# Three up tiles kept on chip, gate integers and half of the products on GpSimd, and a reordered start and end of the attention part

## What was changed

- Up tiles 6, 7 and 8 are kept (6 and part of 7 in WORK, the rest of 7 in XQ, 8 in the buffers of the sigmoid); ScalarE copies all 18 blocks out. Only tiles 0 to 5 are computed again. The product stage goes through the tiles in ORDER.
- All gate integers move to GpSimd (before: VectorE took 9 half tiles, ScalarE the rest).
- In the product stage GpSimd multiplies the half tiles with p = 1; VectorE the others, and it rounds three half tiles that ScalarE rounded. The product is stored as int32, not float32.
- The late maxima are spread by a TensorE transpose, two VectorE operations and a TensorE matmul.
- At the end of the attention part: the last normalisation is halved between ScalarE and VectorE, the last transpose comes behind the maximum of x, tile 0 of x is split in two halves, and GpSimd begins the late weights only after the second tile of x is split.
- At its beginning: batches of the first normalisation are (6, 10), (10, 13), (13, NCH); VectorE takes the mix products of group 1 from ScalarE; the first weight products, weight_low and the means move in the order.

```diff
-KEPT = 2
+KEPT = (6, 7, 8)
+AGAIN = (0, 1, 2, 3, 4, 5)
+ORDER = (8, 7, 0, 6, 1, 2, 3, 4, 5)
+AHEAD_ON_DVE = (0, 1, 3)
-WARM = (8, 8, 6, 7, 12)
+WARM = (8, 8, 6, 7, 12, 9)
...
+        def product_units():
+            parts = [[(0, 0, 3), (1, 3, 6)] for _ in ORDER]
+            parts[0] = [(0, 0, 1), (1, 1, 2), (0, 2, 3), (1, 3, 6)]
+            parts[-1] = [(0, 0, 3), (1, 3, 4), (0, 4, 5), (1, 5, 6)]
...
+        def on_pool(n):
+            _, p, a, b, j = PRODUCTS[n]
+            return p == 1 and b - a == 3
...
@@ block.gpsimd
-            pool.wait_ge(S["x_scale"], 1)
+            pool.wait_ge(S["xl"], 3)
             for n in range(1, 3):
                 weight_integers(n)
                 weight_products(n)
...
-            total(1, 1, 2)
-            total(2, 2, 4)
-            total(3, 4, 5)
+            def gate_integers(n, p, a, b, j):
+                if n >= 4:
+                    pool.wait_ge(S["g2_ready"], n - 3)
+                nc.gpsimd.tensor_scalar(gq[n % 4][:, 0:(b - a) * FT], gate(j, a, b), col("gate_factor"), None, ALU.mult
+                                        ).then_inc(S["gq_ready"], 1)
+            def gate_times_up(n, p, a, b, j):
+                pool.wait_ge(*quantised(n))
+                pool.wait_ge(S["uq_ready"], n + 1)
+                nc.gpsimd.tensor_tensor(gate(j, a, b).bitcast(I32), g2q[p][:, 0:(b - a) * FT], uq[p][:, 0:(b - a) * FT],
+                                        ALU.mult).then_inc(S["o_pool"], 1)
...
@@ block.tensor
+            def spread_maxima(n, a, b):
+                k = b - a
+                pe.wait_ge(S["loc"], n + 1)
+                nc.tensor.transpose(PSUM[0:k, MAX_BANKS[n], 0:P], amax[:, a:b], ident[:]).then_inc(S["xrow"], 1)
+                pe.wait_ge(S["xdiag"], n + 1)
+                nc.tensor.matmul(PSUM[:, MAX_BANKS[n], P:P + k], ones[0:k, :], xdiag[0:k, 0:k], start=True, stop=True).then_inc(S["xall"], 1)
...
+            spread_maxima(0, 0, 3)
+            t2(NALL - 1)
             warm_up(WARM[2], ident, DECAY_BANK)
             pe.wait_ge(S["xq_ready"], NALL)
             loop(pe, NF, gate_step)
...
+            def up_free(j, m):
+                t = AGAIN.index(j)
+                if t == 0:
+                    pe.wait_ge(S["u_kept"], M * 2 + m + 1)
+                    if m == 3:
+                        spread_maxima(2, 2, 4)
+                else:
+                    pe.wait_ge(S["uq_ready"], unit_of(AGAIN[t - 1], m) + 1)
+            for j in AGAIN:
+                product(j, wuT, S["d_psum"], up_free)
...
@@ block.scalar
+            sigmoid(*GATES[0])
+            for unit in GATES:
+                n, p, a, b, j = unit
+                if n + 1 < len(GATES):
+                    sigmoid(*GATES[n + 1])
+                sigmoid_integers(*unit)
+                if j == KEPT[1]:
+                    keep(j, 2 * p, 4 * p + 2)
+                elif j in KEPT:
+                    keep(j, a, b)
...
+            def factors(n, p, a, b, j):
+                if n >= 2:
+                    act.wait_ge(*multiplied(n - 2))
+                if not ahead_on_dve(n):
+                    nc.scalar.activation(g2q[p][:, 0:(b - a) * FT], gate(j, a, b), ACT.Copy,
+                                         scale=col("g2_factor")).then_inc(S["g2q_act"], 1)
+                if j in AGAIN:
+                    act.wait_ge(S["d_psum"], M * AGAIN.index(j) + b)
+                else:
+                    act.wait_ge(S["u_kept"], M * KEPT.index(j) + b)
...
@@ block.vector
+            dve.wait_ge(S["xi"], 2)
+            for h in range(CH):
...
+                nc.vector.tensor_copy(hi, whole).then_inc(S["xh"], 1)
+                dve.wait_ge(S["xh"], h + 1)
+                nc.vector.tensor_tensor(lo, whole, hi, ALU.subtract).then_inc(S["xl"], 1)
...
-            integers_ahead(*first_units()[3], 0)
...
+            for unit in PRODUCTS:
+                n = unit[0]
+                if not on_pool(n):
+                    gate_times_up(*unit)
+                if n + 2 < NU and ahead_on_dve(n + 2):
+                    integers_of_product(*PRODUCTS[n + 2])
+                if n:
+                    o_max(*PRODUCTS[n - 1])
+            o_max(*PRODUCTS[-1])
```

More of the change, by code:

```diff
@@ L156, in fused_block @@
         U = 3 * FT // 2
[L158 to L163, removed]
+        gq = [WORK[:, k * U:(k + 1) * U].bitcast(I16) for k in range(4)]
+        sq = [WORK[:, (4 + k) * U:(5 + k) * U].bitcast(U16) for k in range(2)]
+        sg = [WORK[:, 6 * U:8 * U], WT[:, 0:2 * HID]]
+        kept6 = WORK[:, 8 * U:8 * U + M * FT].rearrange("p (m t) -> p m t", m=M)
+        kept7a = WORK[:, 8 * U + M * FT:8 * U + (M + 2) * FT].rearrange("p (m t) -> p m t", m=2)
+        kept7b = XQ[:, KEPT[0] * 4 * C:(KEPT[0] + 2) * 4 * C].rearrange("p (m t) -> p m t", m=M - 2)
+        kept8 = [s.rearrange("p (m t) -> p m t", m=3) for s in sg]
+        g2q = [WORK[:, 0:U].bitcast(I16), WORK[:, 2 * U:4 * U].bitcast(I32)]
+        uq = [WORK[:, U:2 * U].bitcast(I16), WORK[:, 4 * U:6 * U].bitcast(I32)]
         OU = M * CT // 2
@@ L259, in last_units, with ahead_on_dve, nth, multiplied @@
             return [(n, 0, 0, 3), (n + 1, 1, 3, 4), (n + 2, 0, 4, 5), (n + 3, 1, 5, 6)]
+        GATES = [(*unit, 0) for unit in first_units()] + [(*unit, j) for j in range(1, NF) for unit in units(j, 2)]
+        def product_units():
+            parts = [[(0, 0, 3), (1, 3, 6)] for _ in ORDER]
+            parts[0] = [(0, 0, 1), (1, 1, 2), (0, 2, 3), (1, 3, 6)]
+            parts[-1] = [(0, 0, 3), (1, 3, 4), (0, 4, 5), (1, 5, 6)]
+            flat = [(p, a, b, j) for j, part in zip(ORDER, parts) for p, a, b in part]
+            return [(n, *unit) for n, unit in enumerate(flat)]
+        PRODUCTS = product_units()
+        def on_pool(n):
+            _, p, a, b, j = PRODUCTS[n]
+            return p == 1 and b - a == 3
+        def ahead_on_dve(n):
+            _, p, a, b, j = PRODUCTS[n]
+            return p == 0 and b - a == 3 and j in AHEAD_ON_DVE
+        def nth(n, kind):
+            return sum(kind(k) for k in range(n + 1))
+        def multiplied(n):
+            return (S["o_pool"], nth(n, on_pool)) if on_pool(n) else (S["o_dve"], n + 1 - nth(n, on_pool))
+        def quantised(n):
+            return (S["g2q_dve"], nth(n, ahead_on_dve)) if ahead_on_dve(n) else (S["g2q_act"], n + 1 - nth(n, ahead_on_dve))
+        def unit_of(j, m):
+            return next(n for n, p, a, b, t in PRODUCTS if t == j and a <= m < b)
+        def kept(j, a, b):
+            if j == KEPT[0]:
+                return [kept6[:, a:b, :]]
+            if j == KEPT[2]:
+                return [kept8[a // 3][:, a % 3:a % 3 + b - a, :]]
+            return [t for t in (kept7a[:, a:min(b, 2), :] if a < 2 else None, kept7b[:, max(a, 2) - 2:b - 2, :] if b > 2 else None)
+                    if t is not None]
         SCALARS = ("x_step", "x_recip", "gate_unit", "gate_step", "gate_factor",
@@ L464, in _ @@
                 weight_products(n)
[L466 to L471, removed]
-            total(1, 1, 2)
-            total(2, 2, 4)
-            total(3, 4, 5)
+            def gate_integers(n, p, a, b, j):
[8 more added lines that the diff above has]
+                                        ALU.mult).then_inc(S["o_pool"], 1)
+            for k in range(4):
+                pool.wait_ge(S[f"h2_out{k}"], 16 * len(range(k, NALL, 4)))
+            pool.wait_ge(S["scal"], 1)
+            for unit in GATES:
+                gate_integers(*unit)
+            for unit in PRODUCTS:
+                if on_pool(unit[0]):
+                    gate_times_up(*unit)
         @block.tensor
@@ L619, in _ @@
             wo(NV - 1)
-            for c in range(NV - 4, NALL):
+            for c in range(NV - 4, NALL - 1):
                 t2(c)
@@ L633, in product @@
                         for k, (a, b) in enumerate(PAIRS):
+                            if done is S["g_psum"] and m == 0 and not later(j) and k < 2:
+                                pe.wait_ge(S["xl" if k else "xh"], ih + 1)
                             last = nc.tensor.matmul(PSUM[:, m, :], wT[a][:, ih, m * P:(m + 1) * P],
@@ L666, in _ @@
                 last.then_inc(S["prep_t"], 1)
+            spread_maxima(1, 1, 2)
             def up_max_free(j, m):
-                if later(j):
+                if isinstance(j, int) and j > KEPT[0]:
+                    pe.wait_ge(S["u_kept"], M * (j - 1 - KEPT[0]) + m + 1)
+                elif later(j):
                     if m % 3 == 0:
@@ L676, in up_max_free @@
                     pe.wait_ge(S["g_sb"], M * (NF - 1) + m + 1)
[L678 to L692, removed]
-                else:
-                    with pe.Fori(a, b) as j:
-                        product(j, wuT, S["d_psum"], lambda j, m: up_free(j, m, before))
+            loop(pe, KEPT[0] + 1, lambda j: product(j, wuT, S["u_psum"], up_max_free))
+            for j in KEPT[1:]:
+                product(j, wuT, S["u_psum"], up_max_free)
+            def up_free(j, m):
```

(142 more changed lines are left out.)

149 lines of the change are left out of this document (63 added, 86 removed).

## The program it belongs to

```python
def act_qdq(x):                      # one scale for the whole tensor
    scale = max(max(abs(x)) / 32767, 1e-12)
    return clip(round(x / scale), -32768, 32767) * scale

h = h + attn(layernorm(h))           # k, v, r projections, two scans over time, sigmoid(r) * wkv / wk, Wo
x = act_qdq(layernorm(h))
up = act_qdq(x @ qdq4(w_up).T)       # 768 hidden; weights in 4 bits, blocks of 32
gate = act_qdq(x @ qdq4(w_gate).T)
sig = clip(round(sigmoid(gate) * 65536), 0, 65535) / 65536
gate = act_qdq(gate * sig)
o = act_qdq(gate * up)
h = h + o @ qdq4(w_down).T
```

## Baseline

| | us |
|---|---|
| median of 3 runs | 534.57 |
| the profiled execution: its own time / its span | 539.11 / 537.3 |
| TensorE matmul busy | 483.5 (90%) |
| VectorE busy | 453.9 (84%) |
| ScalarE busy | 334.8 (62%) |
| GpSimd busy | 172.0 (32%) |
| L986 and L990, ScalarE: gate times sigmoid, and up, to integers | 29.4 and 25.6 |
| L1383 and L1388, VectorE: product of the integers, and its maximum | 32.2 and 31.9 |
| L972, ScalarE: copy of one kept block of up, each | 0.586 |
| mean granted TensorE clock | 0.951 |

### One profiled run, no edit

How to read it: one execution, slowest core, us unless ns; L and a number is a source line. 1 busy time by engine, 2 the same in 40 slices (tenths; PEclk the granted TensorE clock), 3 DMA queues, 4 the chain that set the end, 5 groups by cost and what they waited for, 6 DMA issues and landing times.

```text
span 537.3 us, 7326 instructions
## 1 busy us (share of the span) xinstructions
PE 483.5 (90%) x2364; PEld 291.4 (54%) x2364; DVE 453.9 (84%) x627; ACT 334.8 (62%) x440; POOL 172.0 (32%) x185
## 2 busy tenths in 40 slices
PE   8688399799999997689999899999989895999997
PEld 7554265465656557534444444444434342788886
DVE  2878989999999999499999989999979989555552
ACT  2454566586877554536555699998598876533430
POOL 0478587789898765184000000000000000000000
PEclk9889699999999999779999989999999898799999
DMA  8900010001011010100000000000000001134433
GB/s 327 422 1 0 1 41 20 20 20 41 20 40 40 21 39 20 41 1 0 0 0 0 2 0 0 0 1 0 1 0 0 0 0 39 40 119 139 134 123 112
DMA packets 11874, 24.49 MB, mean 46 GB/s; under 512 B 1221, under 2 KB 5957, under 8 KB 11466
## 3 DMA queue, kind: packets, MB, share of 16 engines
q1 hardware_dynamic: 11552, 24.12, 12.5%
q10 hardware_dynamic: 298, 0.09, 0.1%
HBM read 14.77 MB, written 9.44 MB: 45 GB/s over the span
## 4 chain that ended last, share of the span: by engine, by line
PE 34%; DVE 22%; ACT 4%; issue 2%; POOL 0%; DVEq 0%; ACTq 0%
PE PSUM L634 18%; PE PSUM L710 13%; DVE gmax L1314 6%; DVE BIG L1324 5%; DVE gmax L1286 2%; DVE gmax L1281 2%; ACT WORK L986 1%; DVE WORK L1331 1%; ACT WORK L990 1%; PE PSUM L565 1%; DVE gmax L1388 1%; PE PSUM L546 1%; PE PSUM L558 1%; DVE BIG L1148 1%; DVE BIG L1383 1%
## 5 line engine op out<-in xcount | busy, mean ns | idle before, releaser
L634 PE MATMUL PSUM<-XQ,WT 128*128 (+1 forms) x936 | 208.0, 385 | 10.8 <-ACT WORK L990 4.6
L634 PEld LDWEIGHTS PSUM<-XQ,WT 128*128 128x128 f16 x936 | 92.2, 99 | 126.2 <-issue 13.5
L516 PE MATMUL PSUM<-BIG 128*128 128x512 f32 x216 | 98.3, 593 | 3.1 <-POOL BIG L405 1.8
L710 PE MATMUL PSUM<-WT,XQ 128*128 128x256 f16 x648 | 72.2, 275 | 0.0
L710 PEld LDWEIGHTS PSUM<-WT,XQ 128*128 128x128 f16 x648 | 64.0, 99 | 8.1 <-issue 0.2
L469 POOL PARTITION_ALL_REDUCE tot<-amax x3 | 1.1, 360 | 202.6 <-DVE amax L1234 202.6
L516 PEld LDWEIGHTS PSUM<-BIG 128*128 128x128 f32 x216 | 39.6, 190 | 40.7 <-issue 37.8
L1148 DVE RECIPROCAL BIG<-BIG 128x512 f32<-128x512 f32 x18 | 60.0, 3331 | 0.0
L900 ACT COPY BIG<-PSUM 128x512 f32 (+1 forms) x54 | 31.6, 585 | 36.8 <-PE PSUM L634 36.8
L546 PE MATMUL PSUM<-BIG 128*128 128x256 f32 x144 | 41.0, 410 | 10.0 <-POOL BIG L432 9.9
L1015 ACT ACTIVATE WORK<-BIG,sc 128x1536 int16 (+1 forms) x17 | 26.8, 1575 | 34.1 <-DVE XQ L1425 34.0
(11 more groups left out here) (141 smaller groups left out, 751.5 us busy)
## 6 DMA issues: line engine op xcount, KB each, us to landing
h_scratch<-WORK SPq DMA_DIRECT2D x18, 256.0 KB, 2.0
XQ<-h_scratch SPq DMA_DIRECT2D x18, 256.0 KB, 2.7
out<-WORK SPq DMA_DIRECT2D x16, 256.0 KB, 2.2
XQ<-in_txt SPq DMA_DIRECT2D x1, 2560.0 KB, 22.8
BIG<-in_tokx SPq DMA_DIRECT2D x3, 768.0 KB, 6.5
BIG<-in_proj SPq DMA_DIRECT2D x1, 1024.0 KB, 14.5
XQ<-in_txt SPq DMA_DIRECT2D x1, 1024.0 KB, 16.2
BIG<-in_wg SPq DMA_DIRECT2D x1, 768.0 KB, 10.0
```

Of the source, the lines that this page charges most:

```text
L516: last = nc.tensor.matmul(PSUM[:, bank, :], projT[n][:, ih, oh * P:(oh + 1) * P], x[ih], start=(ih == 0), stop=(ih == CH - 1))
L634: last = nc.tensor.matmul(PSUM[:, m, :], wT[a][:, ih, m * P:(m + 1) * P], xq[:, bass.ds(j, 1), 2 * b:2 * b + 2, ih, :].rearrange("p j r t ...
L710: last = nc.tensor.matmul(PSUM[:, p, s * C:(s + 1) * C], op[p][b][:, m, s * P:(s + 1) * P], wdT[a][:, m, :], start=(m == 0 and k == 0), st ...
```

## A guess before measuring

VectorE was taken to pace the up stage, then TensorE and ScalarE; recomputed matmuls weighed on the product stage. Sum: 534.6 - 4 (hand-over) - 4.5 (up) - 8 (product) - 1 (beginning) + 2.5 = 519.6; predicted 520 us, range 512 to 529.

## On the chip

Change in run time: +3.2%.

The kernel became slower: 552.72 us (median of 4 runs, 551.79 to 553.66) against 534.68 us, a ratio of 1.0315 with a 95% interval of 1.0269 to 1.0361. The profiled execution took 552.44 us with a span of 550.6 us. The profiled execution of before (539.11 us, span 537.3 us) was some 4 us above the median of its kernel, so differences between the two traces add up to 13.3 us, and not to the 18.0 us of the medians.

The account below looks back on a forecast made before the run.

Parts of the forecast that it names:

- all gate integers at 1.49 us per 128x1536: Up stage: GpSimd needs 1.49 us for the same 128x1536 conversion, so it can take all 20-odd gate integers.
- a way to end slower: Whole kernel: GpSimd and VectorE slow each other throughout; integer products 6 us, gate integers over 4; about 540 us; slower 0.06.
- 74 us instead of 79: Up stage: VectorE relieved of gate integers, TensorE (7.7 us a tile) and finally ScalarE's copies limit; 4 to 5 us less.
- minus 8 us forecast: Product stage: two tiles of 36 matmuls disappear, 60 us instead of 68.4.
- 15 us until the first recomputed tile is fetched: Product stage: first recomputed tile freed after two kept ones, about 15 us in; five more make 53, tail 6.5.
- GpSimd's product: Product stage: GpSimd's products, estimated at 2.8 to 3.5 us, about fit beside ScalarE's 3.1 us per unit.
- The beginning: Start of the attention part: its reordering gives 1 us.
- the hand-over: Attention to feed-forward: holding GpSimd back starts gates some 2 us sooner, ends the gate stage some 4 sooner; 4 taken.
- the first two splits: Hand-over: beside GpSimd's late weights, VectorE's cast takes 1.93 us instead of 0.34; two splits of x lose about 2.5 each.
- spreading the maxima over TensorE: Three maxima go over TensorE and VectorE instead of GpSimd's 0.37 us reduction: 1.5 us more.
- a lower granted clock: Product stage: TensorE pauses and may restart at a lower granted clock, 1 us more.

## Review

### Why the prediction was wrong

It said 520 us, in a range of 512 to 529 us, and faster; the kernel took 552.72 us.

**The main cause: GpSimd's multiplication.** The forecast let GpSimd take all gate integers at 1.49 us per 128x1536, so that TensorE, at 7.7 us a tile, would be the limit of the up stage. That price was read from GpSimd's clamp of the weights, which has the same engine, shape and types (float32 to int16) but takes a minimum and a maximum. The multiplication takes 4.69 us, two of them 9.4 us a tile; GpSimd worked without a pause for 84 us, and the up stage grew from 79.7 to 101.6 us. With a clamp put in place of the multiplication, on the same tiles and with the same waits (the integers have other values), the operation took 1.57 us, the stage 84.9 us and the kernel 535.07 us, as much as before (ratio 0.9998, 0.9979 to 1.0018). That is the 18 us by which the kernel became slower. Moving the gate integers to GpSimd alone, in the kernel of before, cost 27 us (562.10 us, one run). Two other explanations fell. A multiplication by an immediate in place of the column took 4.65 us, so the operand from memory costs next to nothing. And contention with VectorE does not set it: two multiplications of 128x512 that ran while VectorE was idle took 1.57 and 1.55 us, the same 3 ns per column. The Trainium skill, GPSIMD Engine Reference, section "Engine selection", says that one-input operations on GpSimd are roughly line-rate. The clamp agrees at about 1 ns per column (ScalarE's conversions of the same tile take 1.02 ns), the multiplication with 3.05 ns does not. What makes this multiplication three times as dear as the clamp stays open: a product of two float32 tiles of the same size took 2.78 us, so multiplying alone does not explain it, and neither the conversion of the product to int16 nor the form with one operation in place of two was tested by itself.

The forecast had a way to end slower in which gate integers take over 4 us, with 540 us in all and a chance of 0.06. It had their size right and the mechanism wrong, since it took contention for the cause. Its 540 us came from a product stage of 82 us with integer products of 6 us; that stage took 67.6 and the products 3.44. It had no term for the up stage, where the time was lost.

**The up stage would not have shrunk with a fast operation either.** The forecast had 74 us instead of 79, because VectorE, relieved of its gate integers, would leave the pace to TensorE. But TensorE was full already: in the trace of before it did 288 matmuls in 62.64 us without a pause, 7.8 us a tile, and VectorE's round took 7.6. With the fast clamp TensorE's pace was the same 7.8. So there was nothing to gain in the middle, and the end became longer. The forecast left some 5 us for it (nine tiles at 7.7 us are 69 of its 74). Measured were 11.5 us from the ninth tile to the end of the stage, against some 7 in before: the copies of tile 7's second half wait for the whole tile, and then VectorE has some 16 us of products and maxima in a row. With the gate integers back on ScalarE and VectorE in their old order, the stage took 89.6 us, and the kernel 539.04 us, still 0.5% above before.

**The product stage: minus 8 us forecast, minus 0.8 measured.** The forecast's sum was 15 us until the first recomputed tile is fetched, 38 for the five others, and a tail of 6.5. The 15 and the 6.5 came true (14.9 and 6.5). The 38 does not follow from the forecast's own price: five tiles at the 8.3 us that it read from the trace are 41.5, which makes 63 us and a gain of 5. Measured were 46 us. Four of the five tiles took 8.2 us each, as before; the first of them, tile 1, took 13.3, because ScalarE takes tile 6, a kept one, between tiles 0 and 1: tile 1's results were fetched late, and TensorE paused until 28 us into the stage. But the order is not all of it: with kept and recomputed tiles alternating, the stage still took 65.2 us. GpSimd's product, forecast at 2.8 to 3.5 us and measured at 3.44, was priced right, and it does fit beside ScalarE's work on the other half tile. What was left out is that it and ScalarE take turns on the one pair of buffers of its own half tile, 3.44 us and then 3.1, a period of 6.61 us a tile; and ScalarE's own work, 6.2 us a tile over nine tiles, hardly allows a shorter stage.

**The beginning gave more and the hand-over less than forecast.** The forecast for the start of the attention part was minus 1 us; the largest x were known 6.5 us earlier in the trace. Some of that belongs to the profiled execution of before, which was slow for its kernel by 4 us: the run with only the gate integers moved, whose attention part is that of before, had the maxima spread 1.5 us earlier than the trace of before. So about 5 us are the change's, and no run took its reorderings apart. The hand-over was forecast at minus 4 us. The hold on GpSimd did what was forecast for the casts of x, 0.43 us instead of 1.93, and the gates started 2.6 us sooner relative to the maxima, but only 2.1 us were left at the end of the gate stage. The forecast said that the first two splits lose 2.5 us each; in the trace of before the first loses 2.7 and the second, of which only the cast is slow (1.68 us against 0.34), 1.3.

**The small terms and the sum.** The forecast had 1.5 us for spreading the maxima over TensorE. From the last local maximum to the next stage's first work the second spread took 2.8 us instead of 1.5, and the third 5.2 instead of 3.6. It had 1 us for a lower granted clock: at the beginning of the product stage, after pauses of 6.9 and 10.2 us, TensorE ran at a granted clock of 0.73 and 0.78, and 36 matmuls took 10.1 us (7.7 at the full clock in before); but the chain runs over ScalarE and GpSimd there, and the last 144 matmuls ran at 0.95 as before. With the fast clamp, the gains of 9 us before the up stage in the traces meet 5 us of loss in it and next to nothing elsewhere. That leaves the 4 us by which the trace of before is too long, and by the medians the two kernels are equal.

### What to carry to other kernels

Price an operation on GpSimd by a row of the same operation, not only of the same shape and types: a clamp and a multiplication differed by three. Before work is moved to an idle engine, multiply its price by the count in the stage and compare it with the stage's length; 18 half tiles at 4.7 us fill 84 us, more than the 80 us that the stage had. Before a stage is expected to shrink because its slowest engine is relieved, look at how far the next one is behind: TensorE needed 7.8 us a tile where VectorE needed 7.6, so nothing could be gained but at the ends. And where two engines take turns on one buffer, add their times on it (here 3.44 and 3.1 us a tile) and compare the sum with each engine's own work.

### What the runs showed of the hardware

- GpSimd, 128x1536, float32 to int16: minimum and maximum with immediates 1.47 us in 15 of 17 tiles; multiplication by a column 4.69 us on average (4.15 to 4.78), by an immediate 4.65 us. Multiplication of 128x512: 1.57 us, also with VectorE idle.
- GpSimd, product of two float32 tiles of 128x1536 to float32: 2.78 us; of two int32 tiles to int32: 3.44 us, steady within 0.03 us.
- VectorE's product of two tiles from on-chip memory took 1.75 us alone, 2.31 us on average beside GpSimd's multiplications and 1.82 us with the clamps, of which few ran beside it; its maxima, with one such input, stayed at 1.74 us. A clamp begun 0.2 us into a product took 2.91 us instead of 1.47, and a product begun 0.2 us into a clamp 2.88 us instead of 1.75. The Trainium skill, SBUF — State Buffer, section "Who interferes with whom", says that a VectorE instruction with two inputs from there contends with a GpSimd instruction that reads from there, and one with a single input does not, outside the fast modes. The trace agrees.
